# Where ScalarE copies and squares a projected tile in a fused attention and feed-forward layer

**Profile.** The page is one execution under the profiler, slowest core; times in us unless marked ns, Lnnn a source line. Parts: engine busy times, 40 slices in busy tenths (PEclk is TensorE's granted clock), DMA queues, the critical chain, the costliest instruction groups (busy, mean ns, idle before and its releaser), DMA issues.

```text
span 865.5 us, 19887 instructions
## 1 busy us (share of the span) xinstructions
PE 737.1 (85%) x7341; PEld 469.4 (54%) x7366; DVE 727.8 (84%) x2189; ACT 521.5 (60%) x1054; POOL 244.0 (28%) x246
## 2 busy tenths in 40 slices
PE   2755888878988887898888789988798999999998
PEld 2522544434554543464544345544356888888887
DVE  7798889999998999998899999899953777766675
ACT  2621687888668787866888886798994112121111
POOL 4510354545345444533445444000000000000000
PEclk9955899999999999999999999999999999999999
DMA  6143001022230102323011221400011101111100
GB/s 208 57 145 90 5 2 50 26 63 87 69 105 2 50 27 63 88 71 103 3 41 35 63 87 52 123 2 4 2 51 49 49 25 37 37 50 49 50 25 24
DMA packets 53627, 46.94 MB, mean 54 GB/s; under 512 B 7734, under 2 KB 47257, under 8 KB 53532
## 3 DMA queue, kind: packets, MB, share of 16 engines
q1 hardware_dynamic: 51532, 43.37, 16.9%
q10 hardware_dynamic: 2000, 2.31, 0.8%
HBM read 28.61 MB, written 16.78 MB: 52 GB/s over the span
## 4 chain that ended last, share of the span: by engine, by line
PE 38%; DVE 38%; ACT 14%; DMA 4%; issue 3%; SPq 1%; ACTq 1%; POOL 0%; DVEq 0%; POOLq 0%
DVE maxj L865 11%; ACT probs L750 10%; DVE mfull L869 9%; PE sc L1297 8%; PE ov L1383 5%; PE mx L1438 5%; PE mx L1165 5%; DVE picked L1086 4%; PE sc L1217 3%; PE mx L1190 3%; PE mx L1297 3%; DMA xin<-in_L_attn_x_dram 2%; DVE xnT L998 2%; PE sc L1212 2%; DVE hhi L999 1%
## 5 line engine op out<-in xcount | busy, mean ns | idle before, releaser
L750 ACT ACTIVATE probs<-sc,escale 128x512 f32<-128x512 f32 (+1 forms) x640 | 379.0, 649 | 67.8 <-PE sc L1217 57.1
L615 POOL TENSOR_TENSOR wlook<-wlook,picked 128x484 f32<-128x484 f32 x144 | 178.0, 1243 | 251.9 <-DVE picked L1086 251.4
L865 DVE CUSTOM_DVE_ANT_0 maxj<-mx,causal 128x128 bf16<-128x128 f32 (+3 forms) x512 | 219.6, 488 | 10.1 <-PE mx L1190 8.2
L869 DVE TENSOR_REDUCE mfull<-mx 128x1 f32<-128x512 f32 x256 | 163.0, 684 | 19.3 <-PE mx L1190 19.1
L1383 PE MATMUL ov<-probs,vaug 128*32 128x256 f32 (+1 forms) x2560 | 159.0, 366 | 0.0
L1190 PE MATMUL mx<-ks,qs 48*128 48x512 f16 (+3 forms) x768 | 116.4, 340 | 48.1 <-DVE mfull L869 20.3
L1217 PE MATMUL sc<-qs,ks 50*128 50x256 f16 (+1 forms) x1280 | 118.5, 263 | 27.7 <-ACT probs L750 27.0
L1383 PEld LDWEIGHTS ov<-probs,vaug 128*32 128x32 f32 x2560 | 67.0, 109 | 68.4 <-issue 40.4
L561 POOL TENSOR_TENSOR rstd<-var,minus_half 128x4 f32<-128x4 f32 (+1 forms) x12 | 15.4, 1284 | 291.4 <-DVE var L805 291.4
L704 ACT ACTIVATE probs<-sc 128x512 f32<-128x512 f32 x40 | 23.9, 598 | 119.4 <-PE sc L1297 85.1
L1217 PEld LDWEIGHTS sc<-qs,ks 50*128 50x128 f16 x1280 | 47.2, 95 | 83.2 <-ACT probs L750 66.5
(11 more groups left out here) (147 smaller groups left out, 1255.1 us busy)
## 6 DMA issues: line engine op xcount, KB each, us to landing
parts_scratch<-parts SPq DMA_DIRECT2D x16, 512.0 KB, 3.2
qs<-parts_scratch SPq DMA_DIRECT2D x90, 64.0 KB, 2.2
ks<-parts_scratch SPq DMA_DIRECT2D x90, 64.0 KB, 2.2
xres<-in_L_attn_x_dram SPq DMA_DIRECT2D x32, 128.0 KB, 2.2
x_scratch<-x2t SPq DMA_DIRECT2D x32, 128.0 KB, 1.7
xin<-x_scratch SPq DMA_DIRECT2D x8, 512.0 KB, 4.1
out_dram<-x2t SPq DMA_DIRECT2D x32, 128.0 KB, 1.8
xin<-in_L_attn_x_dram SPq DMA_DIRECT2D x3, 1024.0 KB, 6.8
```

The costliest lines, as they stand in the source:

```text
L615: nc.gpsimd.tensor_tensor(w, w, picked[:, step % 2, 0:LW], ALU.add).then_inc(picked_free, 1)
L750: nc.scalar.activation(probs[:, u % NPROBS, par * HP:(par + 1) * HP, 0:w], sc_bank(u, par)[:, :, 0:w], ACT.Exp, scale=escale[:, 0:1]).then ...
L865: last = nc.vector.tensor_tensor_reduce(out=maxj[:, k, col:col + w], in0=src, in1=causal[:, BANK - w:], scale=1.0, scalar=LEAST, op0=ALU.a ...
L869: last = nc.vector.reduce_max(mfull[:, at], src, AX_X)
```

**Old kernel.**

- median of 3 runs: 871.83 us (871.43 to 871.98)
- the profiled execution's own time: 867.36 us
- its span in the profile: 865.5 us
- TensorE matmul busy: 737.1 us (85%)
- VectorE busy: 727.8 us (84%)
- ScalarE busy: 521.5 us (60%)
- GpSimd busy: 244.0 us (28%)

**Computes.**

```python
def _rmsnorm(x, w):
    xf = x.astype(jnp.float32)
    y = xf * jax.lax.rsqrt(jnp.mean(xf * xf, axis=-1, keepdims=True) + EPS)
    return (y * w).astype(x.dtype)
...
qkv = x @ w_qkv + b_qkv
q, k, v = jnp.split(qkv, 3, axis=-1)
q = _rmsnorm(q, q_ln_w)
k = _rmsnorm(k, k_ln_w)
...
scores = jnp.einsum('bhqd,bhkd->bhqk', q, k) * scale
scores = jnp.where(causal[None, None], scores, min_val)
probs = jax.nn.softmax(scores, axis=-1)
out = jnp.einsum('bhqk,bhkd->bhqd', probs, v)
...
x = x + _L0_attn_ref(_layernorm(x, axis=-1), ...)
x = x + _L0_ffn_ref(_layernorm(x, axis=-1), ...)
```

**Patch.** The copy of a projected tile out of PSUM and its squares were one job of ScalarE, behind the exponentials of the second unit of the projection's period. Now the copy stands in the following period, between the two halves of the exponential of its first unit, and frees the bank by itself; the squares read the copy in SBUF and stand between the two halves of the exponential of the second unit. The norms (R: GpSimd's roots are asked for as before, VectorE's multiplications move) stand one period later. The transpose T stays where it was.

```diff
-                for p, kind in ((0, "X"), (1, "QK"), (2, "R"), (4, "T")):
+                for p, kind in ((0, "X"), (1, "QK"), (3, "R"), (4, "T")):
                     jobs[FIRST_X + 2 * t + p].append((kind, t))
...
+        qk_copied = sem("qk_copied")
...
+            def qk_copy(t):
+
+                act.wait_ge(misc_act, n(misc_act))
+                k, m = banks.of("QK", t)
+                nc.scalar.copy(qkraw[:, t % 2, :], m).then_inc(qk_copied, 1)
+                act.wait_ge(qk_copied, n(qk_copied))
+                act.sem_inc(bank_free[k], 1)
+
+            def qk_squares(t):
+
+                for i in range(2):
+                    last = nc.scalar.activation(sqj[:, i, :], qkraw[:, t % 2, i * D:(i + 1) * D], ACT.Square,
+                                                accum_out=ss[:, t % 2, i:i + 1])
+                last.then_inc(ss_ready, 1)
...
-                    elif kind == "QK":
-                        qk_part(job[1])
...
+                        if par == 0:
+                            for job in jobs.get((u - 2) // 2, []):
+                                if job[0] == "QK" and u % 2 == 0:
+                                    qk_copy(job[1])
+                                elif job[0] == "QK":
+                                    qk_squares(job[1])
```

**Outcome.** Run time went up by 1.4%.

The changed kernel takes 879.57 us (median of 5 runs, 878.14 to 884.38), the one before 871.43 us in the same comparison. The ratio is 1.0138, 95% interval 1.0112 to 1.0164: slower by 1.4%. These two medians alone differ by 8.1 us, 0.9%; the kernel before was run again beside each experiment, with medians of 868.18 to 868.96 us, and against those the changed kernel is 1.2 to 1.3% slower. The profiled execution of the changed kernel took 881.86 us.

A forecast was written before the change was run, and what follows sets the result against it. VectorE's 4.5 us left per stretch, about 13 us over three, was taken to bound any gain; 7 - 2.5 - 2 = 2.5 us saved gave 869.3 us, with 8 in 10 between 863 and 877.

The forecast's parts named there:

- The next exponential can begin 0.9 us earlier: ScalarE, after a tile's projection: exponential starts some 0.9 us earlier; 0.3 us saved per tile, 24 tiles, 7 us.
- ScalarE's lateness costs 0.1 us per tile, since much of it is hidden: Cast and next exponentials after the second unit come about 0.6 us later, mostly hidden: 0.1 us per tile, 2.5 us lost.
- Later norms put VectorE's work where it had waited: 0.84 us of norm work moves into odd periods, where VectorE waited; counted within the 7 us saved.
- GpSimd waits for the squares ahead of its additions, 2 us: Where two table steps meet a late root, three times a batch, VectorE may stand a few tenths: 2 us lost.
- The way to the other side: ScalarE, 84% busy, closes the loop itself: 0.6 us late less 0.3 regained per tile adds about 7 us, 879 us; slower: 0.34.

**Why the prediction was wrong.**

**The main cause.** The kernel became about 1% slower, and about half of the time lost in the tiles' preparation comes from ScalarE's copy of a projected tile out of PSUM, about 1.5 us of 2.95 us in a batch's seven tile distances: it was taken out of a gap and put in front of work that others wait for. Before, ScalarE had nothing else to do when the projection ended: TensorE was only then making the scores of the next unit, and the copy ran in that gap. Afterwards ScalarE idles through it (idle for scores 12.3 us in the first batch's tiles, 1.9 us before, when it waited another 6.3 us for the projection), and the copy stands between exponentials. What stands behind it in ScalarE's queue then comes later: the second half of the exponential, the next unit, and the cast of the transposed tile, behind which VectorE subtracts. In two kernels in which GpSimd was asked for the roots a period later and only the copy's place differed, putting the copy back took the time from 883.3 to 876.0 us, and from 878.1 to 873.7 us in the runs at the same mean clock, 0.965. The seven tile distances of a batch (first to eighth cast of X, called a stretch here) went from an estimated 60.7 to 59.05 us at full clock.

At full clock a stretch grew from 58.5 to 61.5 us in each of three batches: about 1.5 us for the copy's place, 0.8 to 1.0 us for GpSimd's additions that collide with VectorE, 0.6 us for the later norms, and nothing for the squares' own place (-0.1 us). Three times 2.95 us is 8.9 us, about 10 with the eighth tile of each batch; the medians differ by 8.1 us and the runs at equal clock by 9.6 us. The profiled executions differ by 14.6 us, because in the changed one the clock of TensorE fell three times inside these stretches, at about 1.4 us each, and not once before.

**"The next exponential can begin 0.9 us earlier": right, but no kernel became shorter by it.** After the projection's end it began at 0.6 us and not at 1.5 us. In the first batch TensorE's matmuls of scores waited 1.9 us for exponentials instead of 4.2 us. The prediction booked 0.3 us saved per tile, 7 us in all, the later norms included. No such gain appeared in any run. With the copy put back, the roots later, and the squares and norms as changed, the exponential began 0.8 us after the projection's end, and a stretch still took 59.05 us against 58.5 us before.

**"ScalarE's lateness costs 0.1 us per tile, since much of it is hidden": the step that failed.** The cast of the transposed tile did come later (4.0 us instead of 3.55 us after the projection's end), and the later norms did hide some of it: VectorE waited 14.0 us for that cast with them and 19.7 us without. But it had waited 8.9 us before. Saved and lost together, the new order was booked as 0.2 us gained per tile. The same terms, the places of copy and squares and the later norms, came to 2.0 us lost in seven distances, 0.3 us per tile; the copy's place alone costs 1.5 us, 0.2 us per tile. The sum took VectorE, 91% busy in these stretches, for the bound. ScalarE, 83% busy, was on the same loop: where the squares were left out (with the copy in its new place and the roots asked for a period later), 5.3 us less of ScalarE's work made a stretch 3.1 us shorter.

**"Later norms put VectorE's work where it had waited": wrong in sign.** Alone they make the kernel slower, ratio 1.0037 (1.0017 to 1.0057), and a stretch 0.6 us longer. TensorE then waits for a norm before it transposes it in 6 places, 7.0 us in all, against 3 places and 3.9 us before. With the whole change it is 18 places and 12.9 us, but the number doesn't set the time: with the copy put back and the roots later it is 18 places and 13.9 us, and a stretch takes 59.05 us, against 59.16 us with the later norms alone. Which wait makes the 0.6 us is not shown.

**"GpSimd waits for the squares ahead of its additions, 2 us": right cause, another mechanism, and a size that fits by luck.** The prediction had VectorE stand where two of its table steps meet a late root. It never waited there. GpSimd's waits for the squares grew from 6.8 to 26.4 us in the first batch, so ScalarE, no longer VectorE's pick, released the addition. Two instructions of VectorE per batch met it: a table pick took 1.07 instead of 0.47 us and a cut of maxima 1.23 instead of 0.19 us. Asking for the roots a period later removed every such case and 0.8 us per batch, 2.4 us in all. Only the cut cost time: its tile distance fell from 8.95 to 8.23 us, and that of the pick stayed at 8.50 us.

**The way to the other side was named, and its mechanism was borne out in the main.** "ScalarE closes the loop itself", 0.6 us late less 0.3 us regained per tile, was to add 7 us and end at 879 us; it stood beside a sum that forecast 2.5 us saved, with 0.34 for slower. The 0.3 us lost per tile is what copy, squares and norms came to. That the median, 879.57 us, lies within 0.6 us of it is partly luck: that branch had nothing for the collisions, 2.4 us or more, nor for the clock.

What stays open: which of the works behind the copy carries its 1.5 us. The kernel without squares shows that ScalarE's queue is on the path, but the squares stood in front of both a second half of an exponential and the cast. Open too is why the clock falls more often in some of these kernels. The mean granted clock of all runs was 0.967 before (in the 35 runs beside the experiments), 0.964 with the change, 0.966 with the later norms alone and 0.965 with copy and squares moved alone, but 0.957 with the copy put back, 0.959 with the roots later, 0.962 with both, and 0.961 with the squares left out. The fourth tile distance fell to 0.83 in two of three batches of the changed kernel and stayed at 1.00 in the first, with the same instructions; in both cases TensorE had waited 0.91 us for VectorE (once at 131.06, once at 286.84). In single runs it decides several us: the kernel with the roots later ran from 878.06 us at a mean clock of 0.965 to 886.90 us at 0.956.

**What to carry to other kernels.**

An engine's idle time in front of a job can be the cheapest place that the job has: before moving it, ask what would fill the gap, and which casts and exponentials now queue behind the job. A job that moves within one engine's queue also moves the moment at which others are released: a GpSimd addition started by a late signal can hold VectorE without a wait in the trace, only as an instruction longer than its siblings. Whether that costs anything is read from the distance around it: of two such instructions here, one cost 0.7 us and the other nothing. When variants differ by a per cent, compare stretches and runs at the same granted clock; here two repairs (the copy alone put back, the roots alone asked for later) shortened the schedule by 1.4 and 0.8 us per batch, and their medians, 881.3 and 883.3 us, were no better than 879.6 us.

**What the runs showed that was not expected.**

- VectorE's pick, 0.47 us in 141 of 144 cases, took 1.07 us when it began 0.41 us into a 1.21 us addition of GpSimd; the cut, 0.19 us, took 1.23 us when it began 0.03 us into one. A norm was stretched too (0.95 instead of 0.35 us at 114.13, with the norms at their old place). In the changed kernel the subtraction out of PSUM at 114.36, under the same addition as the pick, took its usual 0.42 us. The Trainium skill, SBUF — State Buffer, "Who interferes with whom", says that VectorE shares its second pair of SBUF ports with GpSimd, and that when an instruction of VectorE needs that pair too, whoever issues first holds it for the whole instruction and the other one fully blocks; the trace agrees, as pick and cut ended 0.27 and 0.05 us after the addition.
- In the changed kernel the granted clock fell for part of a tile distance (0.83 over 10.16 us) although TensorE was busy 8.24 of 8.76 us in the same distance without a fall, and its longest wait there was 0.91 us.
- Squares read from the copy in SBUF took 418 ns each, from PSUM 390 ns.
